# Graph attention rows: ten of 32 steps with picked and unpicked masks in half-width matmul pairs

### What is the reference?

```python
def _L1_gnn_ref(x, W, b, a, adj_matrix):   # N = 4096 nodes, 8 heads of 16
    node_feats = (x @ W.T + b).reshape(num_nodes, num_heads, half)
    logit_parent = (node_feats * a[None, :, :half]).sum(axis=-1)
    logit_child = (node_feats * a[None, :, half:]).sum(axis=-1)
    attn_logits = logit_parent[:, None, :] + logit_child[None, :, :]
    attn_logits = jax.nn.leaky_relu(attn_logits, 0.2)
    attn_logits = jnp.where(jnp.abs(adj_matrix)[..., None] != 0.0, attn_logits, 0.0)
    attn_probs = jax.nn.softmax(attn_logits, axis=1)
    out = jnp.einsum('ijh,jhc->ihc', attn_probs, node_feats)
    return out.reshape(num_nodes, -1)
```

### Which lines change?

In steps 4 and 5 of every six (ten of the 32 of a pass) VectorE also makes a second mask, edges xor picked, which marks the unpicked edges. TensorE leaves out the all-edges matmuls of these tiles and multiplies each half of the weights by its own mask: v of a head by picked and z by unpicked for the first head, z by unpicked and v by picked for the second, so 8 matmuls with 51 output rows each, at partitions 0 and 64 of the same bank. The two halves of the weights are therefore spread to columns 0 to 50 and 64 to 114, with zeros in the gap, and the other steps' picked matmuls have 115 output rows. The all-edges matmuls of later tiles, which run two ahead, are issued before step 4 and not between 4 and 5. Edge bytes become -2 instead of 2, so that the unpicked sum comes with the sign of the difference. ScalarE takes both heads' comparisons in every third step instead of every fourth.

```diff
-    PAIR = 4 * PART
+    HALF = P // 2
+    SUMS = HALF + PART
+    PAIR = 2 * SUMS
...
+        SPLIT = 2 * (TILES // 6)
+        SPLIT_RING = 2
...
-            return (0,) if j % 4 else (0, 1)
+            return (0,) if j % 3 else (0, 1)
...
+        def split(j):
+
+            return j % 6 >= 4
...
+            others = t.sbuf("others", [P, SPLIT_RING, 2, WORDS], I32)
...
-                                for tile in range(LEAD + 1) if first else (j + LEAD,):
+                                ahead = range(LEAD + 1) if first else (j + LEAD,)
+                                if split(j):
+                                    ahead = (j + LEAD, j + LEAD + 1) if j % 6 == 4 else ()
+                                for tile in ahead:
...
-                                    for hf in range(2):
+                                    for hf in () if split(tile) else range(2):
...
                                 pe.wait_ge(picked_ready, n * TILES + (j + 1))
+                                if split(j):
+                                    pe.wait_ge(others_ready, n * SPLIT + splits(j) + 1)
...
-                                        last = nc.tensor.matmul(
-                                            sel_ps[0:2 * PART, i, hf, :],
-                                            vz[:, j, g, i * 2 * PART:(i + 1) * 2 * PART],
-                                            mask(picked[:, (n * TILES + j) % RING, i, hf * (WORDS // 2):(hf + 1) * (WORDS // 2)]),
-                                            start=first, stop=final_)
+                                        cols = slice(hf * (WORDS // 2), (hf + 1) * (WORDS // 2))
+                                        chosen = picked[:, (n * TILES + j) % RING, i, cols]
+                                        if split(j):
+                                            for part in range(2):
+                                                last = nc.tensor.matmul(
+                                                    sel_ps[part * HALF:part * HALF + PART, i, hf, :],
+                                                    vz[:, j, g, i * SUMS + part * HALF:i * SUMS + part * HALF + PART],
+                                                    mask(others_of(n, j)[:, i, cols] if part != i else chosen),
+                                                    start=False, stop=False)
+                                        else:
+                                            last = nc.tensor.matmul(sel_ps[0:SUMS, i, hf, :], vz[:, j, g, i * SUMS:(i + 1) * SUMS], mask(chosen),
+                                                                    start=first, stop=final_)
                                 last.then_inc(step_mm, 1)
...
+                                if split(j):
+                                    dve.wait_ge(picked_ready, n * TILES + (j + 1))
+                                    nc.vector.tensor_tensor(
+                                        others_of(n, j), picked[:, (n * TILES + j) % RING, :, :],
+                                        edges[:, j:j + 1, :].broadcast_to([P, 2, WORDS]),
+                                        ALU.bitwise_xor).then_inc(others_ready, 1)
```

More of the change, by code:

```diff
@@ L362, in take_chunk @@
                     dve.wait_ge(parts_mm, c + 1)
-                    nc.vector.tensor_scalar(counts[0:1, cs], count_ps[0:1, cc, :], -0.5, float(N),
+                    nc.vector.tensor_scalar(counts[0:1, cs], count_ps[0:1, cc, :], 0.5, float(N),
                                             ALU.mult, ALU.add).then_inc(counts_ready, 1)
@@ L378, in run @@
                             in1=adj[:, k % RING, :, :], op0=ALU.max, op1=ALU.mult).then_inc(square_ready, 1)
-                        nc.vector.tensor_scalar(edges[:, k % RING, :, :].bitcast(FP8), adj[:, k % RING, :, :], 0.0, 2.0,
+                        nc.vector.tensor_scalar(edges[:, k % RING, :, :].bitcast(FP8), adj[:, k % RING, :, :], 0.0, -2.0,
                                                 ALU.not_equal, ALU.mult, saturate=False).then_inc(mask_ready, 1)
@@ L1081, in attention @@
         cmax_col = s.sbuf("cmax_col", [P, 1])
-        wt, parent_block = s.sbuf("wt", [P, P]), s.sbuf("parent_block", [P, P])
         bcol, acol, pcol = s.sbuf("bcol", [P, 1]), s.sbuf("acol", [P, 1]), s.sbuf("pcol", [P, 1])
         heads8 = s.sbuf("heads8", [P, HEADS])
-        blocks = s.sbuf("blocks", [P, P])
         with Scope(nc, "nodes") as t:
@@ L1092, in attention @@
             ident = t.sbuf("ident", [P, P])
+            wt, parent_block, blocks = (t.sbuf(n, [P, P]) for n in ("wt", "parent_block", "blocks"))
             child8 = t.sbuf("child8", [P, HEADS])
@@ L1097, in attention @@
             SLAB = 4
-            KINDS = ((w_v, 0, 0), (w_z, 0, PART), (w_z, 1, 2 * PART), (w_v, 1, 3 * PART))
+            KINDS = ((w_v, 0, 0), (w_z, 0, HALF), (w_z, 1, SUMS), (w_v, 1, SUMS + HALF))
             full, rest = (t.sbuf(n, [P, len(KINDS), SLAB, HEADS // 2, COLS]) for n in ("full", "rest"))
@@ L1110, in attention @@
             feat_cast, feat_rest = t.sem("feat_cast"), t.sem("feat_rest")
-            cast = t.sem("cast")
+            cast, gaps_zero = t.sem("cast"), t.sem("gaps_zero")
             left = t.sem("left")
@@ L1206, in _ @@
                 def _(pool):
+                    for at in (PART, SUMS + PART):
+                        nc.gpsimd.memset(vz[:, :, :, at:at + HALF - PART], 0.0).then_inc(gaps_zero, 1)
                     pool.wait_ge(step, 2)
@@ L1289, in attention @@
         BIG = 2.0 ** 64
-        ONES = 0x40404040
+        ABSENT = 0xC0C0C0C0 - (1 << 32)
+        SPLIT = 2 * (TILES // 6)
+        SPLIT_RING = 2
         HOLE_TILES = {0: (0, 1), **{2 * (m - 1): (m,) for m in range(2, 16)}}
@@ L1298, in act_heads, with splits @@
         def act_heads(j):
-            return (0,) if j % 4 else (0, 1)
+            return (0,) if j % 3 else (0, 1)
         def compared(j):
-            return j - j // 4
+            return j - j // 3
+        def split(j):
+            return j % 6 >= 4
+        def splits(j):
+            return j // 6 * 2 + j % 6 - 4
         def finished(m, part):
@@ L1333, in attention @@
             absent_in = [t.sem(f"absent_in{i}") for i in range(2)]
-            raw_ready, cmp_ready, picked_ready, step_mm = map(
-                t.sem, ("raw_ready", "cmp_ready", "picked_ready", "step_mm"))
+            raw_ready, cmp_ready, picked_ready, others_ready, step_mm = map(
+                t.sem, ("raw_ready", "cmp_ready", "picked_ready", "others_ready", "step_mm"))
             holes_ready, holes_used, hole_taken = map(t.sem, ("holes_ready", "holes_used", "hole_taken"))
@@ L1350, in each_chunk, with others_of @@
                 after(ROWS)
+            def others_of(n, j):
+                return others[:, (n * SPLIT + splits(j)) % SPLIT_RING, :, :]
             def mask(words):
@@ L1442, in gather @@
                             pe.wait_ge(den_taken, mixed(c, side, half) + 1)
-                        rhs = sums[0:2 * PART, k, half, :] if k < 4 else zsums[0:2 * PART, k - 4, half, :]
-                        last = nc.tensor.matmul(mix_ps[:, :], gw[0:2 * PART, side, k, :], rhs,
+                        rhs = sums[0:SUMS, k, half, :] if k < 4 else zsums[0:2 * PART, k - 4, half, :]
+                        rows = SUMS if k < 4 else 2 * PART
+                        last = nc.tensor.matmul(mix_ps[:, :], gw[0:rows, side, k, :], rhs,
                                                 start=k == 0, stop=k == 5)
@@ L1461, in run @@
                                         pe.wait_ge(edges_in[tile // BLOCK], (c + 1) * 32)
-                                    for hf in range(2):
+                                    for hf in () if split(tile) else range(2):
                                         last = nc.tensor.matmul(
-                                            pair_ps[0:2 * PART, hf, :], vz[:, tile, g, PART:3 * PART],
+                                            pair_ps[0:2 * PART, hf, :], vz[:, tile, g, HALF:HALF + 2 * PART],
                                             mask(edges[:, tile, hf * (WORDS // 2):(hf + 1) * (WORDS // 2)]),
@@ L1574, in make_holes @@
                             holes[:, unit % 2, :, :], edges[:, tile:tile + QUAD, hf * (WORDS // 2):(hf + 1) * (WORDS // 2)],
-                            ONES, None, ALU.bitwise_xor).then_inc(holes_ready, 1)
+                            ABSENT, None, ALU.bitwise_xor).then_inc(holes_ready, 1)
                     def compare(n, g, j):
@@ L1594, in take_sums @@
                             nc.vector.tensor_tensor(
-                                sums[0:2 * PART, g % 2 * 2 + i // 2, i % 2, :], sel_ps[0:2 * PART, i // 2, i % 2, :],
-                                rho[0:2 * PART, i % 2, :], ALU.mult).then_inc(sums_ready, 1)
+                                sums[0:SUMS, g % 2 * 2 + i // 2, i % 2, :], sel_ps[0:SUMS, i // 2, i % 2, :],
+                                rho[0:SUMS, i % 2, :], ALU.mult).then_inc(sums_ready, 1)
```

(8 more changed lines are left out.)

### What did one profiled run look like?

The page is one execution under the profiler, slowest core; times in us unless marked ns, Lnnn a source line. Parts: engine busy times, 40 slices in busy tenths (PEclk is TensorE's granted clock), DMA queues, the critical chain, the costliest instruction groups (busy, mean ns, idle before and its releaser), DMA issues. The chain is left out here.

```text
span 2263.1 us, 22136 instructions
## 1 busy us (share of the span) xinstructions
PE 1803.7 (80%) x7213; PEld 1010.0 (45%) x7213; DVE 1413.7 (62%) x2061; ACT 1268.8 (56%) x1527; POOL 360.7 (16%) x340
## 2 busy tenths in 40 slices
PE   7899995566994643999999999999999955407993
PEld 2433331555773221555555555555555521305772
DVE  2788883444663266776778677867696752305774
ACT  2344441455671167887878687878787822204451
POOL 0000000573562000000000000000000000572553
PEclk7999996588996666999999999999999986558997
DMA  5699972614664215200310031002201003514665
GB/s 213 222 319 314 315 250 89 261 52 140 212 223 134 78 77 175 78 19 28 103 43 24 1 104 46 29 19 75 70 33 38 1 23 125 230 53 131 215 212 163
DMA packets 136449, 279.26 MB, mean 123 GB/s; under 512 B 17114, under 2 KB 95578, under 8 KB 116762
## 3 DMA queue, kind: packets, MB, share of 16 engines
q1 hardware_dynamic: 126362, 257.36, 34.0%
q0 software_dynamic: 9984, 20.60, 2.7%
HBM read 209.66 MB, written 80.50 MB: 128 GB/s over the span
## 5 line engine op out<-in xcount | busy, mean ns | idle before, releaser
L1541 ACT ACTIVATE rows_picked<-rows_u,rows_big_gap 128x1024 fp8e4<-128x1024 f32 x640 | 691.2, 1139 | 121.5 <-PE rows_sel_ps L1487 103.1
L1487 PE MATMUL rows_sel_ps<-rows_picked,attn_vz 128*102 128x512 fp8e4 x2048 | 530.1, 380 | 28.0 <-DVE rows_sums L1594 22.4
L1650 DVE TENSOR_TENSOR rows_picked<-rows_picked,rows_edges 128x512 int32<-128x512 int32 x512 | 346.0, 685 | 110.3 <-ACT rows_picked L1541 99.2
L1582 DVE TENSOR_SCALAR rows_picked<-rows_u,attn_gap 128x1024 fp8e4<-128x1024 f32 x384 | 286.0, 745 | 130.6 <-PE rows_sel_ps L1487 128.4
L1487 PEld LDWEIGHTS rows_sel_ps<-rows_picked,attn_vz 128*102 128x102 bf16 x2048 | 256.4, 126 | 236.7 <-DVE rows_picked L1650 30.1
L1463 PE MATMUL rows_pair_ps<-rows_edges,attn_vz 128*102 128x512 fp8e4 x1024 | 300.7, 380 | 54.2 <-DMA rows_edges<-edge_bytes 54.2
L302 PE MATMUL graph_feat_ps<-graph_sim,graph_g 128*128 128x512 f32 x512 | 237.0, 606 | 11.1 <-ACT graph_sim L334 11.1
L616 POOL IOTA route_rank_i<- 128x256 int32 x2 | 0.9, 444 | 1512.4 <-issue 1120.0
L954 POOL DMA_INDIRECT sums<-ffn_y_rows,ffn_taken x184 | 193.4, 1051 | 187.4 <-DVE ffn_y_rows L993 144.1
L1463 PEld LDWEIGHTS rows_pair_ps<-rows_edges,attn_vz 128*102 128x102 bf16 x1024 | 130.2, 127 | 176.2 <-issue 101.6
L334 ACT ACTIVATE graph_sim<-graph_sim 128x2048 f32<-128x2048 f32 x64 | 122.3, 1911 | 150.1 <-DVE graph_sim L376 150.1
(11 more groups left out here) (201 smaller groups left out, 2068.8 us busy)
## 6 DMA issues: line engine op xcount, KB each, us to landing
graph_adj<-adj SPq DMA_DIRECT2D x64, 1024.0 KB, 8.0
ffn_wts<-ffn_pack SPq DMA_DIRECT2D x23, 1066.0 KB, 5.5
ffn_wts<-ffn_pack SPq DMA_DIRECT2D x23, 1024.0 KB, 5.0
edge_bytes<-graph_edges SPq DMA_DIRECT2D x64, 256.0 KB, 8.2
rows_edges<-edge_bytes SPq DMA_DIRECT2D x64, 256.0 KB, 3.3
rows_u<-u_rows SPq DMA_DIRECT2D x16, 1024.0 KB, 4.5
ffn_slots<-spare_rows SPq DMA_DIRECT2D x2, 5980.0 KB, 23.2
ffn_taken<-ffn_slots SPq DMA_DIRECT2D x46, 260.0 KB, 5.5
```

What stands on the lines that cost most here:

```text
L1487: last = nc.tensor.matmul(sel_ps[0:2 * PART, i, hf, :], vz[:, j, g, i * 2 * PART:(i + 1) * 2 * PART], mask(picked[:, (n * TILES + j) % RIN ...
L1541: last = nc.scalar.activation(mask(picked[:, (n * TILES + j) % RING, i, :]), u[:, g % 2, i, :], ACT.Relu, bias=big_gap[:, j, h:h + 1], sca ...
L1582: nc.vector.tensor_scalar(mask(picked[:, (n * TILES + j) % RING, i, :]), u[:, g % 2, i, :], gap[:, j, h:h + 1], 2.0, ALU.is_lt, ALU.mult, ...
L1650: nc.vector.tensor_tensor(picked[:, (n * TILES + j) % RING, :, :], picked[:, (n * TILES + j) % RING, :, :], edges[:, j:j + 1, :].broadcast ...
```

### How long did it take before?

| what | value |
|---|---|
| median of 3 runs | 2265.66 us (2262.84 to 2266.37) |
| the profiled execution's own time, and its span | 2264.86 us, 2263.1 us |
| TensorE matmul busy over the span | 1803.7 us, 80% |
| VectorE busy | 1413.7 us, 62% |
| ScalarE busy | 1268.8 us, 56% |
| GpSimd busy | 360.7 us, 16% |
| picked matmuls (`rows_sel_ps`) | 2,048, 530.1 us |
| all-edges matmuls (`rows_pair_ps`) | 1,024, 300.7 us |
| absent-edges matmuls (`rows_hole_ps`) | 768, 205.2 us |

### What happened to the run time?

Run time went down by 1.8%.

The kernel after takes 2225.43 us (median of 4, 2223.17 to 2227.64) against 2265.7 us before: 40.3 us less, ratio 0.9821 with a 95% interval of 0.9804 to 0.9837.

The account below looks back on a forecast made before the run. TensorE was taken to set the pace in the attention rows: 70 us of slots saved, 16 us of form changes back, net about -54; 20 us of waits left about -34, so 2232 us, 8 times in 10 between 2203 and 2274.

Parts of the forecast that it names:

- The mechanism: Attention rows: in ten of 32 steps two all-edges matmuls go and four picked ones become four side-by-side pairs, one slot each.
- Slots: TensorE in the attention rows: 320 matmul slots of 0.22 us go, 70 us less.
- Changing the form of matmuls: TensorE at 80 split blocks: about 0.1 us each way between full-width and half-width matmuls, 16 us back.
- The way to a slower kernel: Split steps: weights can't load behind the running pair, each pair takes 0.32 us, kernel about 2280 us; slower by over 0.2%: 0.25.
- Waits: Attention rows: TensorE waits for masks from fuller VectorE and ScalarE, with few mask buffers to absorb unevenness, some 20 us back.
- both engines towards 90% of the stage: Attention rows: VectorE's added 110 us less 36 us and ScalarE's added 55 us lift both towards 90% of a shorter stage.

### Why was the prediction right, and where two of its terms were off?

The forecast was 2232 us, and 2225.43 us were measured. It rested on a sum of three terms for the attention rows, -70 us for matmul slots (a slot is the 0.215 us from one matmul's start to the next), +16 us for changing between full-width and half-width matmuls, +20 us for waits, together -34 us. The stage, from the first all-edges matmul to the last sums, became 33.9 us shorter. The mechanism was right, but that the sum fits this closely is luck: the changes of form cost 7 us more than forecast, and the waits 8 us less.

- **Main cause, shown.** Two half-width matmuls in different columns of the array, each with a mask of its own, share one slot. The change uses them in ten of 32 steps, two steps at a time; such a block of two steps holds 16 of them and takes 1.85 us, where the twelve full-width matmuls before needed 12 x 0.215 = 2.58 us. With both halves sent to the same columns, and so to the same output rows, and everything else as in the kernel after, the block takes 3.57 us and the kernel 2331.15 us: 105.7 us more, and 65 us more than before the change. So the gain is the overlap, not the narrowness of a matmul and not the smaller number of multiplications. The Trainium skill (TensorE: Matmul & The Clock Gate, Part 3, Measured speedup vs the span model) reports 2.38 times the speed for three matmuls 32 columns wide in three column groups. This trace agrees that column groups run side by side: for two halves it is 3.57 / 1.85 = 1.93 times.
- **Slots.** 320 fewer slots of 0.215 us are 69 us; the forecast had 70.
- **Changing the form of matmuls: right in price, too low in number.** It was set at 0.1 us each way, 80 times in and out. Measured is 0.22 us for in, out and the first pair, but 94 times, as in 14 of the 80 blocks a gather matmul, one of those that combine the sums of an earlier pass, stands between the two steps; and 28 gather matmuls right behind half-width ones cost 0.1 us each. Together that is 23 us. That it lies on the path was shown by putting the full-width all-edges matmuls back between the two steps of each block: 66 more passages each way, and 2239.91 us, 14.5 us slower.
- **The way to a slower kernel did not come.** It needed weights that can't be loaded behind a running pair. The trace has the second pair's weights loading 0.02 us after the first pair's start, in the shadow of that pair, and pair follows pair every 0.215 to 0.24 us.
- **Waits: too high, and wrong in part of the reason.** The forecast had 20 us, and put all of it down to the fuller VectorE and ScalarE. Counted from the starts of all matmuls of the stage (the time beyond the usual distance, where a start is over 0.04 us late), TensorE waited 43.6 us before and 55.6 after: 12 us more. With 69 us of slots and 23 us of passages this gives the stage's 34 us. Without the 160 xors on VectorE the waits were 46.3 us and the kernel took 2216.29 us, 9.1 us less: three quarters of the 12 are the xors'. With 48 comparisons given back from ScalarE to VectorE as well, the waits were 45.4 us and the kernel took 2217.12 us. So no part of the added waits is seen to come from ScalarE's further activations, though a swap does not test them alone. With mask work just as before some 2 us stay. That TensorE, now shorter, catches up with an unchanged mask work more often would fit, but was not isolated. The forecast also had both engines towards 90% of the stage; from 1300 to 1400 us both were at 85, and for VectorE its own numbers (73.5 of 100 us, 74 us more, a stage 34 us shorter) give 84.
- **The new balance of comparisons** was worth nothing by itself: the old kernel with it took 2265.6 us.
- **Outside the stage.** The measured gain is 40.3 us and the stage's is 33.9; the forecast had nothing for the rest. In the profiled pair 5.3 us lie ahead of the stage and 2.5 behind. Of those ahead, 4.2 arise in the first mixture of experts, whose code the change doesn't touch: from its first matmul to its last it took 282.1 us before and 277.9 after. The old kernel with the new balance took 286.3 there, the five other kernels with the new attention layout 277.7 to 281.2, so it wanders by some us from run to run. Whether a part of it belongs to the change was not tried.

### What carries over to other kernels?

Where two matmuls need half the columns or less and different moving data, put their outputs at different column groups, as here at partitions 0 and 64, and they share a slot; count the slots, not the multiplications, and see that the halves don't share columns. Keep such matmuls together and count every passage, also those that other small matmuls make: each cost about 0.1 us here and reached the end of the kernel. Price the extra vector work on the pacing engine's waits: 110 us of xors beside TensorE cost 9 us of the end, and moving 48 comparisons between ScalarE and VectorE nothing that could be measured. A sum that fits shows little until each of its terms has been measured: here two errors of 7 and 8 us cancelled.

### What did the runs show of the hardware?

TensorE did not need the two halves of a pair to stand side by side in its queue. With the four half-width matmuls of one column group issued ahead of the four of the other, in this order in the compiled program too, a matmul of each group still started 0.02 us apart, a block of 16 took 1.87 us (1.85 where the halves stand side by side), and the kernel 2228.0 us instead of the expected 2311. The Trainium skill (TensorE: Matmul & The Clock Gate, Part 3, What overlaps and what doesn't) calls matmuls strictly first in, first out at their starts. This timeline does not agree, and the measurement decides: across column groups a later matmul began before earlier ones of the other group. How far ahead TensorE looks was not measured, beyond the three waiting matmuls that it passed over here.
